# Attention steps in twos on TensorE: scores of two steps, their strips, then the PV products of two steps

## The chip, the cores and the metric

The kernel runs on the eight cores of one Trainium2 chip. Two cores share one sequence of a batch of four: each holds every token of it where all are needed and has half of every tile's tokens (512 of 1,024) as its own. The cores exchange nothing. The metric is device time in microseconds of the slowest core.

## The reference

One block with adaptive layer norm: a state space layer, then attention and a mixture of experts. What the change touches is the attention, 16 heads of 8 dimensions over 1,024 keys, with a softmax:

```python
h = _layernorm(x, axis=-1) * (1 + ca) + sa
x = x + ga * _L0_attn_ref(h, ...)                 # state space layer
h = _layernorm(x, axis=-1) * (1 + cb) + sb
x = x + gb * _L0_ffn_ref(h, ...)

def _L0_ffn_ref(x, ...):
    h = x + _attention(_rmsnorm(x, ln1_w), wq, wk, wv, wo)
    return h + _moe(_rmsnorm(h, ln2_w), gate_w, w1, w2, w3)   # 8 experts, top 2

def _attention(x, wq, wk, wv, wo, num_heads=16):
    ...
    scores = jnp.einsum('bqhd,bkhd->bhqk', q, k) * scale
    probs = jax.nn.softmax(scores, axis=-1)
    out = jnp.einsum('bhqk,bkhd->bqhd', probs, v).reshape(B, S, H)
    return out @ wo.T
```

## The kernel before

The first part, up to about 180 us, is the state space layer and the projections to q, k and v. The attention follows, then eight experts for each half of a core's tokens.

Attention works in 8 units: half the own queries (256) by four heads. A unit has 8 steps, one for each tile of 128 keys, so there are 64 steps (`N`). Three engines share a step.

TensorE computes the scores of the step (`scores(n)`, L1377): four matmuls in bf16, 64 rows of contraction each, heads alternating between the lower and the upper 64 rows of the array, into PSUM banks 0 and 1 for an even step and 2 and 3 for an odd one. It may start when the exponential of step n - 2 is done. ScalarE takes the exponential of both banks at once (L1488) into a ring of four probability tiles. TensorE multiplies them by v (`with_v(n)`, L1392) two steps later (`LAG` = 2): four heads in fp32 side by side, each on 32 columns of the array with all 128 rows, eight matmuls in the profile. It accumulates in bank 6 or 7 over the unit's 8 steps.

The exponential needs the row maxima ahead of it. They come from strips: further score matmuls with queries and keys exchanged (`fill` with kind `s`, L1330), 512 columns into bank 4 or 5 by turns, whose maximum over the keys VectorE takes (L1536). A unit has 16 strips. After its last one VectorE joins the maxima and splits them into three bf16 parts (L1554 to L1566, the chain over the maxima). TensorE then adds them to q as rows of its own (kind `m`, L1338 and L1340), and VectorE copies q back (L1570). From then on the scores of that unit come out less their maximum. A unit's first scores wait for that copy.

The strips of 48 places are worked before the loop. The others are spread over the loop by `SPAN` = 55 steps: entry i of the list has the place 55 i / 79, and `at(n)` gives the entries of step n. Among them are the `m` entries, the transposes of a finished unit's output (kind `o`, L1345, from step 8 (u + 1) + 4 on), and of the first half's attention the projection and router entries (`a`, `p`, `n`, `r`). All of them use banks 4 and 5 by turns in one fixed order, and entry number n waits until the entry before the last one is read:

```python
if n >= 2:
    pe.wait_ge(strip_read, n - 1)
to = bank[:, 4 + n % 2, :]
```

VectorE reads them in the same order (`read`), with nothing else to do in the loop. TensorE runs a step as: scores of step n, the first half of the step's entries, PV of step n - 2, the second half. The four engines have no common barrier; each goes through its own list and waits for semaphores.

Of the kernel before, what the change touches and what calls it, by code (L numbers as in the profile page):

```python
# [1127 lines left out]
def attention_and_experts(nc, ctx, bank, w, keep, ssm, out):  # L1128
# [27 lines left out]
    LAG = 2  # L1156
    N = UNITS * KT
# [110 lines left out]
    def at(place):  # L1268

        return [entry for where, entry in placed if int(where) == place]  # L1270
# [4 lines left out]
    def heads_of(u):  # L1275

        return [(h, (u % QUADS * HEADS + h) // 2, h % 2) for h in range(HEADS)]

    def half_rows(odd):

        return slice(odd * P // 2, (odd + 1) * P // 2)

    def slot_of(h):

        return h % 2 * HEADS // 2 + h // 2

    def queries(u, of=slice(0, COLS)):
        return slice(half_of(u) * COLS + of.start, half_of(u) * COLS + of.stop)
# [76 lines left out]
    def tensor(pe):  # L1365
        MM = nc.tensor.matmul

        def scores(n):
            u, kt = n // KT, n % KT
            if kt == 0:  # L1370
                pe.wait_ge(strip_read, number["m", u] + 1)
            if n >= 2:
                pe.wait_ge(probs_ready, n - 1)
            else:
                ssm["banks_read"](pe, (2 * n, 2 * n + 1))
            for h, pair, odd in heads_of(u):
                last = MM(bank[:, 2 * (n % 2) + odd, h // 2 * COLS:(h // 2 + 1) * COLS],  # L1377
                          k[half_rows(odd), pair, kt * P:(kt + 1) * P], q[half_rows(odd), pair, queries(u)],
                          start=True, stop=True)
            last.then_inc(scores_ready, 1)  # L1380

        def with_v(n):

            u, kt = n // KT, n % KT
            pe.wait_ge(probs_ready, n + 1)
            if kt == 0:
                if u >= 2:
                    pe.wait_ge(o_copied, u - 1)
                else:
                    ssm["banks_read"](pe, (6 + u,))  # L1390
            for h in range(HEADS):
                last = MM(bank[32 * h:32 * h + 32, 6 + u % 2, 0:COLS], v_pad[:, kt, u % QUADS * HEADS + h, :],  # L1392
                          probs[:, n % RING, slot_of(h), :], start=(kt == 0), stop=(kt == KT - 1))
            last.then_inc(pv_done, 1)

        def up(t, e):
            n = t * NE + e
            if n == 0:

                pe.wait_ge(probs_ready, N)  # L1400
            if n >= 2:
                pe.wait_ge(hidden_ready, n - 1)
            for m, ws in enumerate((w1, w3)):
                for i in range(KB):
                    last = MM(bank[:, 2 * m + n % 2, i * BOTH * P:(i + 1) * BOTH * P],  # L1405
                              ws[:, e, i * P:(i + 1) * P], n3T[:, t, :, :].rearrange("p b s -> p (b s)"),
                              start=True, stop=True)
                last.then_inc(up_ready, 1)

        def down(t, e):  # L1410
            n = t * NE + e
            pe.wait_ge(hidden_ready, n + 1)
            if n < 2:

                pe.wait_ge(o_copied, UNITS - 1 + n)
            else:
                pe.wait_ge(added, n - 1)
            for b in range(BOTH):
                for i in range(KB):
                    last = MM(bank[:, 6 + n % 2, b * D:(b + 1) * D], hidden[:, n % 2, i, b * P:(b + 1) * P],  # L1420
                              w2[:, e, i, :], start=(i == 0), stop=(i == KB - 1))
            last.then_inc(down_ready, 1)

        for entry in first:
            fill(pe, entry)
        for n in range(N):
            scores(n)
            todo = at(n)
            for entry in todo[:len(todo) // 2]:
                fill(pe, entry)  # L1430
            if n >= LAG:
                with_v(n - LAG)
            for entry in todo[len(todo) // 2:]:
                fill(pe, entry)
        for n in range(N - LAG, N):
            with_v(n)
        for n in range(STEPS * NE):
            up(*divmod(n, NE))
            if n:
                down(*divmod(n - 1, NE))  # L1440
            for entry in at(N + n):
                fill(pe, entry)
        down(STEPS - 1, NE - 1)
# [162 lines left out]
    def vector(dve):  # L1606
# [44 lines left out]
        for n in range(STEPS * NE):  # L1651
# [6 lines left out]
            for entry in at(N + n):  # L1658
                read(dve, entry)
        add(STEPS - 1, NE - 1)  # L1660
        finish(STEPS - 1)

    return dict(sync=sync, scalar=scalar, gpsimd=gpsimd, vector=vector, tensor=tensor,
                           fill_early=lambda pe, n: fill(pe, early[n]), read_early=lambda dve, n: read(dve, early[n]))

# [135 lines left out]
```

## Time and profile before

| | us |
|---|---|
| median of three runs | 316.94 |
| the three runs | 316.28, 316.94, 324.45 |
| the profiled execution | 318.87 |
| its span on the slowest core | 317.1 |
| spans of the eight cores | 307.8 to 317.1 |
| busy on the slowest core: TensorE, VectorE, ScalarE, GpSimd | 261.0, 234.4, 164.1, 60.8 |

The profile is that of the slowest core, number 3. Times in it count from the start of its span. PE is TensorE's matmuls, PEld its weight loads, DVE VectorE, ACT ScalarE. A row of the timeline joins neighbouring instructions of one kind: its time runs from the first start to the last end, and the matmuls of two rows may overlap. In the rows the probabilities go by the name of the buffer they lie in, `seg_mix`. The granted clock is 1.00 for 2.4 GHz and 0.50 for 1.2 GHz. GpSimd and the DMA queues do nothing in the attention loop that the change touches.

### The profile page before, as it was taken

What the parts mean: (1) busy time and instruction counts of PE and PEld (TensorE: products, weight loads), DVE (VectorE), ACT (ScalarE), POOL (GpSimd) and SP (SyncE); (2) the same over time, 40 slices, a digit from 0 to 9 for tenths busy, and PEclk for the clock granted to TensorE, in tenths of its full rate; (3) what the DMA queues carried; (4) which work ended last, traced back from release to release, by engine and by line L of the source; (5) the groups of instructions that cost most, each with busy time, mean ns of one, the idle gap of its engine ahead of it and who ended that gap; (6) DMA issues with size and microseconds to landing.
All of it is one profiled execution on the core that took longest, in us unless ns stands there. A gap on an engine that the chain in (4) does not pass through costs nothing.

```text
span 317.1 us, 6563 instructions; the slowest of 8 cores (307.8 to 317.1 us)
## 1 busy us (share of the span) xinstructions
PE 261.0 (82%) x2512; PEld 150.6 (47%) x2512; DVE 234.4 (74%) x573; ACT 164.1 (52%) x293; POOL 60.8 (19%) x88
## 2 busy tenths in 40 slices
PE   1888596698498886868675689999999989999994
PEld 1665464665284452313221233333333334989993
DVE  3589969969997757797885877787879743556744
ACT  4556475178448644120310047878878878375220
POOL 9005168136608845000000000000000000000000
PEclk9997879679959977555555559999999999999999
DMA  5947000010015260103027700000000000000000
GB/s 107 233 96 142 5 12 2 0 14 4 0 15 139 58 158 0 32 25 100 21 74 212 296 0 3 2 0 3 2 0 2 2 0 2 1 2 0 20 0 17
DMA packets 26611, 14.28 MB, mean 45 GB/s; under 512 B 13300, under 2 KB 25204, under 8 KB 26196
## 3 DMA queue, kind: packets, MB, share of 16 engines
q1 hardware_dynamic: 26580, 13.86, 17.1%
q8 instruction: 20, 0.33, 0.4%
q14 instruction: 11, 0.09, 0.1%
HBM read 11.04 MB, written 3.60 MB: 46 GB/s over the span
## 4 chain that ended last, share of the span: by engine, by line
PE 45%; issue 16%; POOL 16%; DVE 12%; DMA 5%; ACT 3%; SPq 1%; DVEq 0%; POOLq 0%; ACTq 0%
PE bank L1392 9%; PE bank L1405 8%; PE bank L1330 8%; DVE row_max L1536 7%; POOL x_pad L620 7%; POOL x_to L630 5%; PE bank L1377 4%; PE bank L1420 4%; DMA k<-k_stack 2%; DMA w_in<-in_in_proj_T 2%; POOL x_ds L625 2%; POOL x_dt L613 2%; PE bank L946 1%; PE bank L1338 1%; PE bank L956 1%
## 5 line engine op out<-in xcount | busy, mean ns | idle before, releaser
L1536 DVE TENSOR_REDUCE row_max<-bank 128x1 f32<-128x512 f32 (+1 forms) x128 | 82.8, 686 | 20.2 <-PE bank L1330 18.0
L1488 ACT ACTIVATE seg_mix<-bank 128x1024 f32<-128x1024 f32 x64 | 65.2, 1027 | 38.0 <-PE bank L1377 35.4
L1330 PE MATMUL bank<-k,q 64*128 64x512 bf16 (+1 forms) x160 | 55.2, 433 | 15.5 <-DVE row_max L1536 10.4
L1392 PE MATMUL bank<-seg_mix,v 128*32 128x256 f32 x512 | 41.9, 401 | 0.2 <-ACT seg_mix L1488 0.2
L1330 PEld LDWEIGHTS bank<-k,q 64*128 64x128 bf16 x160 | 12.9, 101 | 60.0 <-DVE row_max L1536 42.1
L1377 PE MATMUL bank<-q,k 64*128 64x256 bf16 x256 | 36.8, 283 | 0.0
L763 DVE SCALAR_TENSOR_TENSOR conv<-pre,conv_w,conv 128x256 f32<-128x256 f32 x48 | 24.4, 562 | 0.0
L1615 DVE TENSOR_TENSOR seg_rhs<-seg_rhs,bank 128x512 f32<-128x512 f32 x16 | 11.0, 687 | 17.2 <-ACT seg_rhs L1473 16.6
L620 POOL TENSOR_TENSOR x_pad<-rows,dt 32x256 f32<-32x256 f32 x32 | 21.8, 680 | 2.0
L1473 ACT ACTIVATE seg_rhs<-bank 128x512 f32<-128x512 f32 x16 | 9.6, 597 | 22.5 <-PE bank L1405 22.4
L1420 PEld LDWEIGHTS bank<-x_to,seg_rhs 128*128 128x128 f32 x128 | 16.6, 191 | 1.1 <-DVE seg_rhs L1615 0.3
L1420 PE MATMUL bank<-x_to,seg_rhs 128*128 128x128 f32 x128 | 17.0, 276 | 0.0
L1392 PEld LDWEIGHTS bank<-seg_mix,v 128*32 128x32 f32 x512 | 10.3, 109 | 14.1 <-issue 10.2
L1377 PEld LDWEIGHTS bank<-q,k 64*128 64x128 bf16 x256 | 12.8, 96 | 8.1 <-ACT seg_mix L1488 1.6
L1405 PE MATMUL bank<-n3T,x_pad 128*128 128x256 f32 x64 | 16.6, 383 | 0.0
L1405 PE MATMUL bank<-n3T,xc 128*128 128x256 f32 x64 | 16.4, 379 | 0.0
L630 POOL TENSOR_TENSOR x_to<-x_dt,decays 32x256 f32<-32x256 f32 (+2 forms) x24 | 16.3, 699 | 0.0
L809 DVE TENSOR_TENSOR seg_mix<-seg_mix,cb_block 128x512 f32<-128x512 f32 x16 | 11.4, 710 | 2.8 <-ACT cb_block L500 2.2
L1405 PEld LDWEIGHTS bank<-n3T,xc 128*128 128x128 f32 x64 | 12.2, 190 | 1.6
L636 POOL TENSOR_TENSOR state<-state,decays 128x256 f32<-128x256 f32 x8 | 5.0, 629 | 40.8 <-PE bank L1016 40.8
L946 PE MATMUL bank<-hT,w_in 128*128 128x256 f32 x32 | 11.7, 511 | 0.3 <-DVE dt_v L697 0.3
L1405 PEld LDWEIGHTS bank<-n3T,x_pad 128*128 128x128 f32 x64 | 10.9, 191 | 1.2 <-issue 0.4
(204 smaller groups left out, 450.5 us busy)
## 6 DMA issues: line engine op xcount, KB each, us to landing
k<-k_stack SPq DMA_DIRECT2D x4, 512.0 KB, 5.7
q<-q_stack SPq DMA_DIRECT2D x4, 256.0 KB, 3.8
x_pad<-in_w_T SPq DMA_DIRECT2D x1, 1024.0 KB, 6.0
xc<-in_w_T SPq DMA_DIRECT2D x1, 1024.0 KB, 8.0
x_to<-in_w_T SPq DMA_DIRECT2D x1, 1024.0 KB, 9.7
seg_rhs<-in_neg_delta SPq DMA_DIRECT2D x4, 192.0 KB
k_stack<-qk_part SPq DMA_DIRECT2D x4, 192.0 KB, 2.2
x_all<-in_u_own SPq DMA_DIRECT2D x1, 512.0 KB, 6.3
```

Of the source, the lines that this page charges most:

```text
L620: last = POOL.tensor_tensor(x_pad[own, s, :, k * HP:(k + 1) * HP], x_rows[own], spread(dt[own, of, heads], HP), ALU.mult)
L630: last = POOL.tensor_tensor(as_heads(x_to[before, s, k, :]), as_heads(x_dt[before, s, :]), spread(decays[before, of, TO_BLOCK + k, heads], ...
L763: V.scalar_tensor_tensor(out=conv[:, n, :], in0=taps, scalar=conv_w[:, n, k:k + 1], in1=conv[:, n, :], op0=ALU.mult, op1=ALU.add).then_inc ...
L809: V.tensor_tensor(mix[:, n % RING, :].rearrange("p (h l) -> p h l", h=HALF), seg[:, n % RING, :].rearrange("p (h l) -> p h l", h=HALF), re ...
L946: last = MM(bank[:, at, j * G * P:(j + 1) * G * P], w_in[:, XBC0 + n * P:XBC0 + (n + 1) * P], hT[:], start=True, stop=True)
L1330: last = MM(to[:, i * (end - begin):(i + 1) * (end - begin)], q[half_rows(odd), pair, queries(of, slice(t * P, (t + 1) * P))], k[half_rows ...
L1377: last = MM(bank[:, 2 * (n % 2) + odd, h // 2 * COLS:(h // 2 + 1) * COLS], k[half_rows(odd), pair, kt * P:(kt + 1) * P], q[half_rows(odd), ...
L1392: last = MM(bank[32 * h:32 * h + 32, 6 + u % 2, 0:COLS], v_pad[:, kt, u % QUADS * HEADS + h, :], probs[:, n % RING, slot_of(h), :], start= ...
L1405: last = MM(bank[:, 2 * m + n % 2, i * BOTH * P:(i + 1) * BOTH * P], ws[:, e, i * P:(i + 1) * P], n3T[:, t, :, :].rearrange("p b s -> p (b ...
L1420: last = MM(bank[:, 6 + n % 2, b * D:(b + 1) * D], hidden[:, n % 2, i, b * P:(b + 1) * P], w2[:, e, i, :], start=(i == 0), stop=(i == KB - 1))
L1488: A(probs[:, n % RING, :, :].rearrange("p h s -> p (h s)"), bank[:, 2 * (n % 2):2 * (n % 2) + 2, :].rearrange("p k s -> p (k s)"), ACT.Exp ...
L1536: V.tensor_reduce(row_max[:, of, r, t * HEADS + heads.start:t * HEADS + heads.stop:heads.step], frm.rearrange("p (h s) -> p h s", h=len(he ...
```

## The change

The loop goes over even n. TensorE issues the scores of steps n and n + 1, then the first half of the two steps' entries taken together, then the PV products of steps n - 2 and n - 1, then the second half. The lists of ScalarE and VectorE, the order of the entries, the banks and all waits stay as they are.

```diff
@@ -1423,13 +1423,16 @@
 
         for entry in first:
             fill(pe, entry)
-        for n in range(N):
+
+        for n in range(0, N, 2):
             scores(n)
-            todo = at(n)
+            scores(n + 1)
+            todo = at(n) + at(n + 1)
             for entry in todo[:len(todo) // 2]:
                 fill(pe, entry)
             if n >= LAG:
                 with_v(n - LAG)
+                with_v(n + 1 - LAG)
             for entry in todo[len(todo) // 2:]:
                 fill(pe, entry)
         for n in range(N - LAG, N):
```

By the places, the entries of a pair fall ahead of and behind its PV products so (pairs 0 to 54, named by their even step): one ahead and two behind in 17 pairs, two and two in 12, 20, 28, 36, 44 and 52, one and one in 14 and 30, two and three in 40, two and one in 42, none and one in 54. Before, a step has one or two entries, and a step with one has it behind PV.

## Rows read from the trace of the kernel before

**Rows 1.** Busy time by stretch of the attention loop: span, engines with instructions, PEclk, DMA share.

```profile
core 3: us, PE busy (x) PEld busy (x) DVE busy (x) ACT busy (x) POOL busy (x), PEclk, DMA share, GB/s
185.00:190.00 5.00, 5.00 (x41) 1.79 (x44) 3.53 (x10) 2.06 (x3) 0.00 (x0) 0.50 0.00 0
190.00:195.00 5.00, 5.00 (x60) 1.84 (x60) 3.65 (x10) 4.02 (x4) 0.00 (x0) 0.94 0.00 0
...
200.00:222.00 22.00, 21.38 (x245) 8.01 (x241) 17.60 (x37) 18.17 (x20) 0.00 (x0) 1.00 0.01 2
257.00:268.00 11.00, 10.66 (x137) 4.11 (x137) 3.64 (x21) 8.89 (x11) 0.00 (x0) 1.00 0.01 1
```

**Rows 2.** Waits in the loop, 183 to 262 us: total, times, longest.

```profile
ACT seg_mix L1488 <- PE bank L1377: 15.4, 21, 1.7
PEld bank L1330 <- DVE row_max L1536: 10.4, 22, 0.8
```

**Rows 3.** Timeline of TensorE over two steps: start, duration, instruction.

```profile
203.66 0.39 PE L1330 MATMUL bank<-k,q 64*128 64x512 bf16 x1
...
204.20 0.64 PE L1392 MATMUL bank<-seg_mix,v 128*32 128x256 f32 x8
204.77 0.39 PE L1330 MATMUL bank<-k,q 64*128 64x512 bf16 x1
...
205.31 0.64 PE L1392 MATMUL bank<-seg_mix,v 128*32 128x256 f32 x8
205.94 0.39 PE L1330 MATMUL bank<-k,q 64*128 64x512 bf16 x1
```

**Rows 4.** Timeline of VectorE in the same stretch and through a chain.

```profile
205.20 1.89 DVE L1536 TENSOR_REDUCE row_max<-bank 128x1 f32<-128x512 f32 x3 [0.41 <-PE bank L1330]
207.47 1.29 DVE L1536 TENSOR_REDUCE row_max<-bank 128x1 f32<-128x512 f32 x2 [0.39 <-PE bank L1330]
...
209.81 1.28 DVE L1536 TENSOR_REDUCE row_max<-bank 128x1 f32<-128x512 f32 x2
```

**Rows 5.** Timeline of TensorE at the end of the loop, where strips are over.

```profile
257.18 0.27 PE L1338 MATMUL bank<-q,ident_h 128*128 128x256 bf16 x1 [1.26 <-DVE max_rows L1566]
...
257.71 0.39 PE L1377 MATMUL bank<-q,k 64*128 64x256 bf16 x4
...
258.61 0.39 PE L1377 MATMUL bank<-q,k 64*128 64x256 bf16 x4
258.93 0.64 PE L1392 MATMUL bank<-seg_mix,v 128*32 128x256 f32 x8
...
266.10 1.07 PE L1392 MATMUL bank<-seg_mix,v 128*32 128x256 f32 x16
...
267.90 0.48 PE L1405 MATMUL bank<-n3T,x_pad 128*128 128x256 f32 x1
```

**Rows 6.** Timeline of ScalarE at the end of the loop.

```profile
258.15 3.77 ACT L1488 ACTIVATE seg_mix<-bank 128x1024 f32<-128x1024 f32 x4 [1.74 <-PE bank L1377]
...
264.42 2.85 ACT L1488 ACTIVATE seg_mix<-bank 128x1024 f32<-128x1024 f32 x3 [0.24 <-PE bank L1377]
```

**Rows 7.** Timeline: strip of step 12, lone strip ahead of PV, strip of step 54.

```profile
199.85 0.39 PE L1330 MATMUL bank<-k,q 64*128 64x512 bf16 x1
...
213.49 0.39 PE L1330 MATMUL bank<-k,q 64*128 64x512 bf16 x1
213.80 0.64 PE L1392 MATMUL bank<-seg_mix,v 128*32 128x256 f32 x8
...
254.75 0.39 PE L1330 MATMUL bank<-k,q 64*128 64x512 bf16 x1
```

**Rows 8.** The chain that ended last, at the low clock: start, duration, piece.

```profile
185.03 0.54 PE bank L1377 x4
...
186.00 1.01 PE bank L1392 x8
...
190.84 0.21 PE bank L1338
```

## Prediction

> **What bounds the kernel now.** I read the busy time by stage first, then the waits inside the attention loop, then the order of TensorE's and VectorE's instructions step by step. The loop of 64 steps fills the span from about 183 to 268 us. The granted clock is 0.50 there until 190 and 1.00 soon after, and TensorE is busy 21.38 of 22 us in a stretch of its middle, VectorE 17.60, ScalarE 18.17 [rows 1]. That alone would make TensorE the bound. The waits say how narrow it is: strips wait for VectorE's maxima (10.4 us, 22 times), and ScalarE waits for scores (15.4 us) [rows 2].
>
> TensorE's order shows why. A strip and the scores of a step start at 203.66, PV at 204.20, the next strip at 204.77: 0.54 + 0.57 = 1.11 us a step. The strip at 205.94 may go only when the strip of 204.77, two before it, has been read, for there are two strip banks. It starts 1.17 us after that strip and 0.63 after PV at 205.31 instead of 0.57 [rows 3]. So a strip bank comes back 1.17 us after its filling began, and today a strip waits 0.06 us for it, because scores and PV lie between. VectorE shows what the 1.17 is: its read starts at 205.20, 0.43 us after the strip, and the other 0.74 us are the read and its signal [rows 3, 4]. Reads in a row come every 0.63 us (1.89 for three, less the overlap). At a unit's last strip the chain over the maxima comes in: of 207.47 to 209.81, 1.08 us are beyond two reads [rows 4].
>
> ScalarE's exponentials are not the bound: where no strips stand around them four in a row take 3.77 us and three 2.85, so one adds 0.92 [rows 6].
>
> **The change, part by part.** No instruction is added or removed, and no DMA is issued in the loop by TensorE's function. Only TensorE's order changes; VectorE and ScalarE keep theirs.
>
> *Switches saved.* Scores alone take 0.32 us to the start of PV, PV 0.57 to the next start (258.61 to 258.93, 204.20 to 204.77 [rows 3, 5]). The two PV steps that stand together at the end take 1.07 us from first start to last end, a single one 0.64, so the second adds 0.43 [rows 5]. At the low clock scores take 0.54 and PV 1.01 [rows 8]. Both grow by what streams: 0.22 and 0.44, which leaves 0.10 and 0.13 us that belong to the switch from one to the other. A pair of steps saves one switch each way: 0.10 + 0.14 = 0.24 us. Two PV steps together cost 0.57 + 0.43 = 1.00 to the next start. The Trainium skill's TensorEngine Tiling page (Key Properties) says that a change of tiling mode drains TensorE; the rows of the two adjacent PV steps agree, and by that rule alone 32 pairs would give 7.7 us back.
>
> *Strips crowded together.* In twos the order round a boundary is: PV, PV, the pair's last strips, scores, scores, the next pair's first strips, PV, PV. By the planner's places most pairs hold three strips, one ahead of the PV products and two behind. I count time from the last strips of one pair to those of the next (a join).
>
> - Two strips, then one (11 of the 21 joins from pair 10 to pair 52). The first two start at 0 and about 0.1 and both scores are issued by 0.65 (0.22 for the strips, 2 x 0.22 for the scores). The next strip needs the bank of the first: 1.17. So TensorE stands for some 0.5 us, with both PV steps, the two strips behind them and the next scores queued behind it. A lone strip ahead of PV takes 0.31 (213.49 to 213.80 [rows 7]; I use 0.32). Then 1.00 for the PV steps: 1.17 + 0.32 + 1.00 = 2.49. Today three strips and two steps take 2.28 (203.66 to 205.94).
> - Two, then two (5 joins). The second waiting strip needs the second read: 0.43 + 0.63 + 0.74 = 1.80, + 0.32 + 1.00 = 3.12.
> - One, then one (1 join). No wait: 0.22 + 0.43 + 0.32 + 1.00 = 1.97.
> - Four joins with a chain or the entry that adds the maxima (`m`, 0.53 us to the next scores, 257.18 to 257.71 [rows 5]). Pairs 18 to 20: the read of the strip ahead starts 0.80 before the join and the chain follows it, so the join's two strips are read from 0.90 and 1.53 on; the output transpose needs the first bank (1.64), `m` the second (2.27), then 0.55 + 1.00: 3.82. Pairs 30 to 32: the chain lets the strip ahead be read from 0.27 on, its bank is back at 1.01, then `m` and PV: 2.54. Pairs 40 to 42: the last strip waits until about 1.65 for the projection's bank and is read from 2.23; chain and the next strip's read end at 2.23 + 0.63 + 1.08 + 0.74 = 4.67, where `m` may start, behind PV. Pairs 42 to 44: `m` is read back after about 1.45 (an estimate: the strip's 1.17 and the longer filling), + 0.32 + 1.00 = 2.77. Together 13.80.
>
> The sum is 11 x 2.49 + 5 x 3.12 + 1.97 + 13.80 = 58.8 us. The same joins take 254.75 - 199.85 = 54.9 today [rows 7]. So these 42 steps lose 3.9 us. Bounds: a lone strip lies between 0.22 (its streaming, as two scores) and 0.43 us ahead of PV, on 16 joins, -1.6 to +1.8 us.
>
> *The end.* From the last strips of pair 52 to the last PV step is 267.90 - 254.75 = 13.15 today, of which TensorE stands for the last chain until 257.18 [rows 5, 7]. In twos the last chain ends 1.06 + 0.63 + 1.08 after the last strips began, so the last `m` starts at 2.85 with two steps' work already done, against one. After it the 0.53 of `m`, 0.44 to the first exponential (257.71 to 258.15 [rows 5, 6]), eight exponentials at 0.92, the output copy and the small exponential (0.6 together, an estimate), and about 0.75 for the last exponential's tail and PV: 12.5. This gains 0.6; between 0 and 1.5.
>
> *The start.* Pairs 0 to 10 run partly at the low clock. Today the third unit's `m` starts at about 190.8 [rows 8]. In twos two PV steps of 1.01 + 0.88 precede the unit's last strip, its maxima and chain follow, and two more PV steps stand ahead of that `m`; with the same joins it is done about 0.5 us later against equal work, and the next unit's `m` adds as much. I take +1.0, between -1 (only switches saved) and +2.5 (each of five joins loses 0.5).
>
> The sum: +3.9 - 0.6 + 1.0 = +4.3 us. The profiled execution took 318.87 us at a span of 317.1, so its span becomes 321.4 and its time 323.2; it lies 1.9 over the median of 316.94. I put the difference on the median: 321.2, rounded to 321.
>
> Where the gain would go: the 0.24 a pair is real, but TensorE spends it, and more, standing at the first strip of the next pair. ScalarE's wait does not lengthen the chain, as two exponentials (1.84 us) fit into a join of 2.49. The Trainium skill's TensorEngine Tiling page (PSUM Bottleneck) warns that a faster TensorE does not speed up the emptying of PSUM; the strip banks are this kernel's case of it.
>
> **Rivals.**
>
> *Faster: the switches are the whole story.* If the wait for the bank stayed hidden, a join of two and one strips would take 0.65 + 0.32 + 1.00 = 1.97, and 32 pairs would save 0.24 each: 7.7 us, 309. For it speaks that TensorE is busy over 95% in the middle and that two PV steps side by side do cost less. Against it stands 204.77 to 205.94: the bank's return takes 1.17 us already today, and the twos leave only 0.65 us of work to cover it. It decides if the bank came back within 0.65 + 0.3 us. This is also where the page's rule on drains alone would land. Chance 0.07.
>
> *No change: the two cancel.* If the first strip in a crowded pair can be read sooner, since VectorE is idle when it arrives, so that the bank is back after 0.95, a join equals today's 2.28: with the end's gain 316 to 317. VectorE is idle today too when the strip of 204.77 arrives, which speaks against it. Chance 0.16.
>
> *Much slower: the low clock lasts longer.* The clock of this core rises at about 190 us, in the loop's denser part [rows 1]. If standing at strips delays that, each step at the low clock costs about 0.54 + 1.01 against 0.32 + 0.57, 0.66 us more; six steps more are 4 us, so 325. Against it: stands of over 1 us (257.18, after 1.26 us idle) today leave the clock at 1.00 for the stretch [rows 1, 5]. It decides from four steps on. Chance 0.15.
>
> **How the numbers follow.** My forecast, the crowded strips, has 0.62: 321, its own range 318.5 to 323.5 from the bounds above. The range that should hold 8 in 10 runs from 316.5, which takes in most of the cancelling case, to 325, which takes in most of the late clock. Two per cent, about what a measurement of this kernel can tell from no change, is 6.3 us: faster means below 310.6, slower above 323.3. Faster: nearly all of the first rival, 0.06. Slower: a sixth of the forecast (0.10) and nearly all of the late clock (0.14), 0.24. The rest, 0.70, is within 2%.
>
> **What would show it.** In the changed profile PV should appear as 16 matmuls in 1.07 us. The first strip after two scores should stand some 0.5 us for VectorE's `row_max` in 11 joins, and the start of one pair to the next be 2.49 us where three strips lie in it. VectorE's share in the middle should fall. If the strip starts right after the scores, the forecast falls and the time is near 309. If the joins are as said but the time differs, look at the start and at the clock.

## The result, and the profile after

| | before | in twos |
|---|---|---|
| median of five runs, us | 316.28 | 321.10 |
| ratio of time, 95% interval | 1 | 1.0169 (1.0116 to 1.0223) |
| span of the profiled execution, slowest core, us | 317.1 (core 3) | 319.0 (core 7) |
| attention loop, mean of eight cores, us | 85.8 | 90.4 |

The change makes the kernel 1.7% slower, or 4.8 us between the medians. Some runs are disturbed, with a lower granted clock on one die; the ratios leave them out, and so does a loop mean given for four cores, but the medians do not. The loop counts here from the start of the first exponential to the first expert matmul. It takes 85.5 to 86.1 us on the eight cores before and 90.3 to 90.9 after: the loss of 4.65 us lies in the loop, on every core alike. The spans of the two slowest cores differ less (1.9 us), since core 7 reaches the loop at 179.50 and core 3 before at 181.83, ahead of anything the change touches.

The busy time by stretch, where the loop is dense (same columns as [rows 1]):

```profile
213.00:235.00 22.00, 19.08 (x240) 8.24 (x232) 16.96 (x34) 16.86 (x20) 0.00 (x0) 1.00 0.01 2
```

TensorE falls from 21.38 of 22 us [rows 1] to 19.08, VectorE from 17.60 to 16.96, ScalarE from 18.17 to 16.86. No engine is nearer to its limit: time is lost to waiting. The waits of the loop say for what (183 to 272 us; before in [rows 2]):

```profile
ACT seg_mix L1491 <- PE bank L1377: 24.7, 27, 2.8
PEld bank L1330 <- DVE row_max L1539: 16.6, 37, 0.6
```

Strips wait 37 times for VectorE's maxima instead of 22, 16.6 us instead of 10.4, and ScalarE waits 24.7 us for scores instead of 15.4. TensorE's timeline shows the place, here two joins of the core in the middle of the loop, which answer to [rows 3]:

```profile
211.35 0.39 PE L1330 MATMUL bank<-k,q 64*128 64x512 bf16 x2
211.58 0.60 PE L1377 MATMUL bank<-q,k 64*128 64x256 bf16 x8
212.52 0.39 PE L1330 MATMUL bank<-k,q 64*128 64x512 bf16 x1 [0.35 <-DVE row_max L1539]
212.84 1.07 PE L1392 MATMUL bank<-seg_mix,v 128*32 128x256 f32 x16
213.84 0.39 PE L1330 MATMUL bank<-k,q 64*128 64x512 bf16 x2
...
218.83 0.39 PE L1330 MATMUL bank<-k,q 64*128 64x512 bf16 x2
219.05 0.60 PE L1377 MATMUL bank<-q,k 64*128 64x256 bf16 x8
220.00 0.44 PE L1345 MATMUL bank<-ident,o_sb 128*128 128x128 f32 x2 [0.34 <-DVE row_max L1539]
220.60 0.39 PE L1330 MATMUL bank<-k,q 64*128 64x512 bf16 x1 [0.16 <-DVE row_max L1539]
220.91 1.07 PE L1392 MATMUL bank<-seg_mix,v 128*32 128x256 f32 x16
221.92 0.39 PE L1330 MATMUL bank<-k,q 64*128 64x512 bf16 x2
```

The two strips at 211.35 and the scores of two steps follow each other closely; then the next strip waits until 212.52, 1.17 us after the first of the two, and PV, now 16 matmuls in 1.07 us, starts 0.32 later. The join is 213.84 - 211.35 = 2.49 us. The 0.35 in the brackets is the idle time after the modelled end of the last scores; since those were issued TensorE has stood longer. The second join has two entries ahead of PV: the second waits for the second read, 220.60 is 1.77 after 218.83, and the join is 3.09 us. VectorE meanwhile waits longer between its reads:

```profile
211.77 1.89 DVE L1539 TENSOR_REDUCE row_max<-bank 128x1 f32<-128x512 f32 x3 [0.63 <-PE bank L1330]
214.27 1.89 DVE L1539 TENSOR_REDUCE row_max<-bank 128x1 f32<-128x512 f32 x3 [0.61 <-PE bank L1330]
```

Three maxima in 1.89 us, then 0.6 us of nothing to read, because the next strips stand behind PV. In [rows 4] these pauses are 0.41 and 0.39 us.

The end of the loop, TensorE (before in [rows 5]):

```profile
256.22 0.39 PE L1330 MATMUL bank<-k,q 64*128 64x512 bf16 x2
...
256.98 1.07 PE L1392 MATMUL bank<-seg_mix,v 128*32 128x256 f32 x16
259.23 0.27 PE L1338 MATMUL bank<-q,ident_h 128*128 128x256 bf16 x1 [1.18 <-DVE max_rows L1569]
...
260.62 0.61 PE L1377 MATMUL bank<-q,k 64*128 64x256 bf16 x8 [0.79 <-DVE q L1573]
...
269.85 1.13 PE L1405 MATMUL bank<-n3T,x_pad 128*128 128x256 f32 x4
```

TensorE stands 1.18 us for the last chain, as before, and then another 0.79 us at 260.62, for VectorE's copy of q. In [rows 5] the scores at 257.71 follow the `m` at once: they belong to a step of the old unit. In twos both of those steps are over already, and the next scores are the new unit's, which need the copy.

ScalarE's exponentials at the end keep their pace (0.92 in [rows 6]):

```profile
261.06 2.85 ACT L1491 ACTIVATE seg_mix<-bank 128x1024 f32<-128x1024 f32 x3 [2.25 <-PE bank L1377]
...
265.35 3.88 ACT L1491 ACTIVATE seg_mix<-bank 128x1024 f32<-128x1024 f32 x4 [0.16 <-PE bank L1377]
```

### The profile page after: what moved, and what is told of

Same layout as the page of the kernel before. It is cut to its first block, busy times and chain, and to the rows that moved or that the text cites. A ratio compares the mean times of both kernels' runs of the same rounds, so it can differ in the third digit from the quotient of the medians.

```text
span 319.0 us, 6563 instructions; the slowest of 8 cores (311.1 to 319.0 us)
## 1 busy us (share of the span) xinstructions
PE 253.3 (79%) x2512; PEld 153.5 (48%) x2512; DVE 234.1 (73%) x573; ACT 162.0 (51%) x293; POOL 61.2 (19%) x88
## 4 chain that ended last, share of the span: by engine, by line
PE 37%; DVE 20%; issue 16%; POOL 16%; DMA 5%; ACT 3%; SPq 2%; DVEq 0%; POOLq 0%; ACTq 0%
DVE row_max L1539 12%; PE bank L1330 8%; PE bank L1405 8%; PE bank L1392 8%; POOL x_pad L620 7%; POOL x_to L630 5%; PE bank L1420 4%; DMA k<-k_stack 2%; DMA x_all<-in_u 2%; POOL x_ds L625 2%; POOL x_dt L613 2%; DVE conv L763 1%; PE bank L1377 1%; PE bank L1338 1%; ACT seg_mix L1491 1%
## 5 line engine op out<-in xcount | busy, mean ns | idle before, releaser
L1491 ACT ACTIVATE seg_mix<-bank 128x1024 f32<-128x1024 f32 x64 | 62.8, 1025 | 44.9 <-PE bank L1377 44.9
L1330 PE MATMUL bank<-k,q 64*128 64x512 bf16 (+1 forms) x160 | 49.7, 434 | 20.8 <-DVE row_max L1539 14.6
L1330 PEld LDWEIGHTS bank<-k,q 64*128 64x128 bf16 x160 | 10.9, 100 | 59.1 <-DVE row_max L1539 48.0
L1392 PE MATMUL bank<-seg_mix,v 128*32 128x256 f32 x512 | 35.1, 393 | 0.1
L1377 PE MATMUL bank<-q,k 64*128 64x256 bf16 x256 | 22.5, 284 | 1.6 <-DVE q L1573 0.8
L1618 DVE TENSOR_TENSOR seg_rhs<-seg_rhs,bank 128x512 f32<-128x512 f32 x16 | 11.0, 687 | 17.2 <-ACT seg_rhs L1476 16.6
L1392 PEld LDWEIGHTS bank<-seg_mix,v 128*32 128x32 f32 x512 | 13.5, 110 | 13.1 <-issue 6.6
L1420 PEld LDWEIGHTS bank<-x_to,seg_rhs 128*128 128x128 f32 x128 | 16.6, 191 | 1.1 <-DVE seg_rhs L1618 0.3
L1405 PE MATMUL bank<-n3T,x_pad 128*128 128x256 f32 x64 | 16.6, 383 | 0.0
L956 PE MATMUL bank<-dta,sums 128*128 128x64 f32 x56 | 11.1, 380 | 0.9 <-ACT conv L469 0.9
```

The lines of the kernel that those rows point to most:

```text
L956: last = MM(bank[:, 1, k * GH:(k + 1) * GH], sums[:, k, :], dta[:, :, 0, :], start=True, stop=True)
L1330: last = MM(to[:, i * (end - begin):(i + 1) * (end - begin)], q[half_rows(odd), pair, queries(of, slice(t * P, (t + 1) * P))], k[half_rows ...
L1491: A(probs[:, n % RING, :, :].rearrange("p h s -> p (h s)"), bank[:, 2 * (n % 2):2 * (n % 2) + 2, :].rearrange("p k s -> p (k s)"), ACT.Exp ...
```

## The experiments

My theory: the twos save switches on TensorE, but they push the strips of a pair together, and with two strip banks the third has to wait for a read. Rivals: the order itself costs the time, by crowding the scores or by starving ScalarE; or the switches decide.

**Cheap reads.** VectorE reads 64 of each strip's 512 columns, in the kernel before and in the changed one, so that a bank comes back sooner:

```diff
-            ... frm.rearrange("p (h s) -> p h s", h=len(heads)), AXX, ALU.max)
+            ... frm.rearrange("p (h s) -> p h s", h=len(heads))[:, :, 0:64 // len(heads)], AXX, ALU.max)
```

> The kernel before, with VectorE's strip maximum taken over 64 of a strip's 512 columns (the rest of the maximum is left out). The bank is back some 0.45 us sooner. Theory (the twos lose by waiting for a strip bank): today's order hardly waits for strips, so only the 0.06 us waits and part of the stands at the chains go: 2 to 4 us less than before, 312 to 314. Rival (the twos lose by the order itself on TensorE or by starving ScalarE): the same here.

> The changed kernel with the same cheap maximum (64 of 512 columns, the rest left out). Theory: the first strip after two scores no longer stands; a join of two and one strips falls from 2.49 to about 1.9 us, one of two and two from 3.09 to about 2.2; the kernel ends 3 to 6 us below the kernel before with the same cheap reads, about 308. Rival: the order itself costs the time, so it stays some 4 us above the cheap kernel before, 317.

Measured against the kernel before: 0.9542 (0.9500 to 0.9584), median 302.54 us, for the order of before, and 0.9448 (0.9397 to 0.9499), 300.41 us, for the twos. Both times lie far below what I expected, since the strips ahead of the loop get cheaper too, which I had left out; so the loop alone is the fair number. It falls from 85.8 to 81.1 us by ones (cores 4 to 7), more than the 2 to 4 us that I gave it, and from 90.4 to 79.5 in twos. The sign turns: with the wait gone the twos are ahead, by 1.6 us in the loop. That speaks for the theory. It is less than the 3 to 6 us that I expected, and TensorE's timeline shows why:

```profile
188.16 0.39 PE L1330 MATMUL bank<-k,q 64*128 64x512 bf16 x2
188.39 0.60 PE L1377 MATMUL bank<-q,k 64*128 64x256 bf16 x8
188.87 0.39 PE L1330 MATMUL bank<-k,q 64*128 64x512 bf16 x1
189.19 1.07 PE L1392 MATMUL bank<-seg_mix,v 128*32 128x256 f32 x16
190.19 0.39 PE L1330 MATMUL bank<-k,q 64*128 64x512 bf16 x1
190.19 1.01 PE L1377 MATMUL bank<-q,k 64*128 64x256 bf16 x8
```

The strip at 188.87 comes 0.71 us after the two, and the join is 2.03 us. But in the next one the eight score matmuls take 1.01 us from first to last instead of 0.60: the second step's scores now wait for ScalarE, whose exponentials follow each other without a pause there. From 184 to 206 us of this core TensorE is busy for 21.11 of 22 us, ScalarE for 19.49 and VectorE for 7.73: with the wait gone, little is left to gain.

**A third strip bank.** All maxima are taken. While one unit's PV bank fills, the other unit's lies idle from its copy on; strips may go there. The part that chooses a bank for each entry is not shown, and the comments stand for what is cut from their lines:

```diff
-        if n >= 2:
-            pe.wait_ge(strip_read, n - 1)
-        to = bank[:, 4 + n % 2, :]
+        before_it = user_before.get(n, n - 2)
+        if before_it >= 0:
+            pe.wait_ge(strip_read, before_it + 1)
+        if n in pv_copied: ...              # the idle PV bank has been copied
+        to = bank[:, strip_bank(n), :]      # 4, 5, or the idle one of 6 and 7
...
+                if u in pv_strips:          # a unit's first PV: strips in its bank are read
+                    pe.wait_ge(strip_read, pv_strips[u] + 1)
```

> The changed kernel with a third strip bank wherever the other unit's PV bank lies idle (three joins of four in a unit); all maxima are taken. Theory: in those joins the third strip waits for nothing, a join of two and one falls from 2.49 to about 2.0, two and two from 3.09 to about 2.6; some 5 to 7 us less than the changed kernel, 314 to 316, no slower than the kernel before. Rival (order or ScalarE): no change, about 321.

> The kernel before with the same third strip bank. Theory: it has only its 0.06 us waits and part of the stands at the chains to give: 0 to 2 us less than before. Rival: the same.

The twos with the third bank: 0.9896 (0.9857 to 0.9935), median 312.70 us, loop 83.3. That is some 8 us less than the twos alone, more than the 5 to 7 expected, and the loop is 7.2 us shorter. Both kinds of join stand in its timeline:

```profile
195.56 0.39 PE L1373 MATMUL bank<-k,q 64*128 64x512 bf16 x2
195.79 0.60 PE L1420 MATMUL bank<-q,k 64*128 64x256 bf16 x8
196.22 0.38 PE L1373 MATMUL bank<-k,q 64*128 64x512 bf16 x1
196.53 1.07 PE L1437 MATMUL bank<-seg_mix,v 128*32 128x256 f32 x16
197.53 0.39 PE L1373 MATMUL bank<-k,q 64*128 64x512 bf16 x1
...
199.74 0.39 PE L1373 MATMUL bank<-k,q 64*128 64x512 bf16 x2
...
200.91 0.39 PE L1373 MATMUL bank<-k,q 64*128 64x512 bf16 x1 [0.35 <-DVE row_max L1584]
```

With a bank free the third strip starts 0.66 us after the first and the join takes 1.97 us, the sum of the pieces without a wait. Where the PV bank is in use the third strip is back at 1.17 us. The order of before gains too: 0.9882 (0.9837 to 0.9927), 313.62 us, loop 82.5. The loop is 3.3 us shorter, where I had expected 0 to 2 us in all. Part of it comes from entries that had stood for a bank at a chain over the maxima, here in the kernel before:

```profile
210.55 0.44 PE L1345 MATMUL bank<-ident,o_sb 128*128 128x128 f32 x2 [0.62 <-DVE row_max L1536]
...
241.90 0.28 PE L1338 MATMUL bank<-q,ident_h 128*128 128x256 bf16 x1 [0.67 <-DVE row_max L1536]
```

With the third bank TensorE stands for 0.30 us at most ahead of the last chain (core 2). The rest of the 3.3 us I did not trace.

With three banks in both orders the twos lose 0.7 us of loop instead of 4.65, so nearly all of the loss hangs on the strip banks. The 0.7 goes with the clock: on five of the eight cores of the twos the granted clock falls again after the stands at the loop's end (core 0: 0.50 from 250.4 to 253.6 us), and they take 83.4 to 83.6 us. The other three take 82.9; by ones the two cores whose clock rises as late as theirs (7.6 to 8.2 us after the first exponential) take 83.0 and 83.1.

**Each half of the change alone.** Scores in twos with PV apart, against the kernel before:

```diff
-        for n in range(N):
+        for n in range(0, N, 2):
             scores(n)
-            todo = at(n)
+            scores(n + 1)
+            todo = at(n) + at(n + 1)
...
-            for entry in todo[len(todo) // 2:]:
+            for entry in todo[len(todo) // 2:][:1]:
+                fill(pe, entry)
+            if n >= LAG:
+                with_v(n + 1 - LAG)
+            for entry in todo[len(todo) // 2:][1:]:
                 fill(pe, entry)
```

PV in twos with the scores apart, against the changed kernel:

```diff
             scores(n)
-            scores(n + 1)
             todo = at(n) + at(n + 1)
             for entry in todo[:len(todo) // 2]:
                 fill(pe, entry)
+            scores(n + 1)
             if n >= LAG:
                 with_v(n - LAG)
                 with_v(n + 1 - LAG)
```

> Scores in twos, PV apart again: scores, scores, strips ahead, PV, one strip, PV, the other strips. Theory (the wait for a strip bank): no strip stands in a join of two and one; its time is the sum of the pieces, 0.65 for the strip and both scores, 0.32 + 0.57 + 0.32 + 0.57 for lone strips and single PV steps, 2.43 instead of 2.49; one of two and two 2.95 instead of 3.09. About 1.5 us less than the changed kernel, 319 to 320. Rival (the crowding of scores or ScalarE costs the time): as the changed kernel, 321.

> PV in twos, the scores apart: scores, the strips ahead, scores, PV, PV, the strips behind. The number of switches between scores and PV is that of the changed kernel. Theory: the first strip still waits 1.17 us for the bank, and now the second scores come behind the wait: joins of 2.71 and 3.34 instead of 2.49 and 3.09, 3 to 4 us more than the changed kernel, 324 to 325. Rival (the switches or the side-by-side scores decide): as the changed kernel, 321, or less.

PV alone is the slowest of all: 1.0281 (1.0230 to 1.0331), which is 325 us at the 316.3 of the kernel before; loop 95.6. It has the same number of switches as the changed kernel. Its join:

```profile
215.20 0.39 PE L1330 MATMUL bank<-k,q 64*128 64x512 bf16 x2
215.43 0.38 PE L1377 MATMUL bank<-q,k 64*128 64x256 bf16 x4
216.37 0.39 PE L1330 MATMUL bank<-k,q 64*128 64x512 bf16 x1 [0.56 <-DVE row_max L1539]
...
216.91 1.07 PE L1392 MATMUL bank<-seg_mix,v 128*32 128x256 f32 x16
217.91 0.39 PE L1330 MATMUL bank<-k,q 64*128 64x512 bf16 x2
```

The strip waits the same 1.17 us with less work in between, the second scores come behind it, and the join is 2.71 us, as expected. So the switches do not decide. The loop is 5.2 us longer than the changed kernel's, where 3 to 4 were expected, and part of that is the clock: on cores 1, 4, 5 and 6 it falls to 0.50 once more inside the loop, and they take 96.0 to 97.3 us. The other four take 94.8 to 94.9, 4.5 us more than the changed kernel.

Scores alone: 1.0119 (1.0086 to 1.0152), 319.83 us, loop 88.5. The interval overlaps that of the changed kernel (1.0116 to 1.0223); the loop is 1.9 us shorter than its 90.4. That is about what was expected, but not by the expected pieces:

```profile
205.14 0.39 PE L1330 MATMUL bank<-k,q 64*128 64x512 bf16 x1
...
205.90 0.64 PE L1392 MATMUL bank<-seg_mix,v 128*32 128x256 f32 x8
206.47 0.39 PE L1330 MATMUL bank<-k,q 64*128 64x512 bf16 x1
206.79 0.64 PE L1392 MATMUL bank<-seg_mix,v 128*32 128x256 f32 x8
207.36 0.39 PE L1330 MATMUL bank<-k,q 64*128 64x512 bf16 x1
207.36 1.09 PE L1377 MATMUL bank<-q,k 64*128 64x256 bf16 x8
```

No strip stands in the first join, and it takes 2.22 us instead of my 2.43, as strip, scores and strip take 0.76 us to the first PV where the pieces give 0.97. In the join from 207.36 on the second scores stand for ScalarE instead (1.09 us for eight matmuls), which has a unit's output copied in between. Here the rival has a part: scores in twos make ScalarE's delays felt.

**The end of the loop.** The strips over 53 steps instead of 55 bring the last `m` into pair 52, behind its PV products, so that two steps of the old unit lie between it and the scores that need it:

```diff
-    SPAN = 55
+    SPAN = 53
```

> The changed kernel with the strips spread over 53 steps instead of 55, so that the last unit's maxima are added behind the PV products of pair 52 and not right ahead of the scores that need them. Theory of the loop's end (scores of step 56 stand 0.79 us for the copy of q, after 1.18 us for the chain): 1 to 2.5 us less than the changed kernel, 319. Rival (ScalarE's exponentials set the end): the same, 321.

> Third strip bank and 53 steps together, in twos. Theory: the two gains are in different places and add: 1 to 2.5 us less than with the third bank alone, 310 to 311, about 2% less than the kernel before. Rival: the denser strips wait for VectorE in the middle and nothing is gained, 313.

The twos with 53 steps: 1.0083 (1.0051 to 1.0115), 319.91 us, loop 89.6, so 0.9 us shorter, a little under the 1 to 2.5 expected. Its end:

```profile
258.48 0.27 PE L1338 MATMUL bank<-q,ident_h 128*128 128x256 bf16 x1 [0.41 <-DVE max_rows L1569]
...
259.01 0.61 PE L1377 MATMUL bank<-q,k 64*128 64x256 bf16 x8
```

The stand for the chain falls from 1.18 to 0.41 us and the one for the copy is gone. With the third bank: 0.9852 (0.9810 to 0.9895), 311.90 us, loop 81.7, 1.6 us shorter than with the third bank alone. Some 0.6 us of this go with the clock, which falls again on no core here: cores whose clock rises as late (7.8 to 7.9 us after the first exponential) take 82.0 us against 82.9.

**The best order with these.** Single steps with both changes, and twos in all pairs but the one that starts a unit's PV:

> The order of before (steps one by one) with the third strip bank and the strips over 53 steps. Shows what the twos themselves add where the bank seldom holds TensorE. Theory: in single steps the end's two stands are mostly covered, so 53 steps give 0 to 1 us against 55: 312 to 313, a little above the twos with the same two changes (311.9). Rival: the order by ones gains as much from 53 steps as the twos did and is no slower than they are.

> Third bank, 53 steps, and twos everywhere but in one pair of each unit, the one whose PV products start a new unit, for which no third bank is free: there scores, PV, strips, scores, PV, strips. Theory: that join falls from 2.49 to 2.28 us, in six units: 1.0 to 1.5 us less than with twos throughout, 310 to 311. Rival: the switches that come back (0.24 us a pair) use up the gain: 312.

Single steps: 0.9914 (0.9885 to 0.9943), 314.05 us, loop 83.2, which is 0.7 us longer than with 55 steps, where I had expected it to be 0 to 1 us shorter; by ones the denser strips only cost. The mixed order: 0.9866 (0.9819 to 0.9913), 312.09 us, loop 82.1, no gain over twos throughout (81.7). Its changed join did fall to 2.28 us, but the next one, with the chain, grew by as much. The best of all is twos with the third bank and 53 steps, 1.5% under the kernel before. Its interval overlaps that of single steps with the third bank and 55 steps (0.9882). So the loop (81.7 against 82.5) shows that the twos bring something once banks suffice, and the time does not.

## Why the prediction was right, and which steps were off

The forecast was 321 us; the median is 321.1. In the loop of the two profiled cores +4.3 us was forecast and 90.35 - 86.07 = 4.28 came. That both agree so closely is luck: the interval of the ratio allows a loss of 3.7 to 7.1 us, the median of before moved from 316.94 to 316.28 us with two more runs, and in the loop the errors of three parts cancel. The parts are cut at the last strips of pair 10 and of pair 52, from the first exponential to the first expert matmul (267.90 before, which the prediction calls the last PV step):

| part, us | forecast | measured |
|---|---|---|
| start, pairs 0 to 10 | +1.0 | 18.27 - 18.02 = +0.25 |
| joins, pair 10 to 52 | +3.9 (58.8) | 58.45 - 54.90 = +3.55 |
| end | -0.6 (12.5) | 13.63 - 13.15 = +0.48 |

- *Switches saved* held. Two PV steps are 16 matmuls in 1.07 us throughout, 1.00 to the next start, and the third bank's join without a wait is the 1.97 that the first rival gave.
- *Strips crowded together* held in size. Joins of two and one take 2.49 (forecast 2.49), of two and two 3.09 (3.12), the chain joins 3.75, 2.55, 4.71, 2.78 (3.82, 2.54, 4.67, 2.77). The join of one and one was mis-sized: 1.76 instead of 1.97; the strip and the scores start there at the same moment, 203.35 (rows below), where the sum put them one after the other. That the loss shrinks from 4.65 to 0.7 us of loop when both orders have a third bank shows the cause.
- *The end* failed: the term had 0.53 us from `m` to the next scores, as in [rows 5]. They started 260.62 - 259.23 = 1.39 us after it. I carried a spacing over from an order in which the old unit's scores come next, and did not ask which wait of `scores` the new neighbour brings. The last `m` also started 3.01 us after the last strips instead of 2.85.
- *The start* was mis-sized: +0.25 instead of +1.0. The term let the `m` of the third unit and that of the next come 0.5 us later each. After the first exponential the one came 189.20 - 179.50 = 9.70 us instead of 190.78 - 181.83 = 8.95, with four PV steps done instead of three; the other 14.23 instead of 14.09, with six done instead of seven. What each cost against equal work stays open. The two PV steps ahead of them at the low clock took 1.86 us, near the 1.89 of the sum:

```profile
184.02 1.93 PE L1392 MATMUL bank<-seg_mix,v 128*32 128x256 f32 x16
185.88 0.61 PE L1330 MATMUL bank<-k,q 64*128 64x256 bf16 x4
...
187.81 1.07 PE L1392 MATMUL bank<-seg_mix,v 128*32 128x256 f32 x16
```

- *The rivals.* The wait was not hidden (first rival), and the bank did not come back sooner although VectorE was idle (second): 1.17 us in every join of two and one. The low clock at the start did not last longer (third): the two PV steps at 187.81, 8.3 us after the first exponential, take 1.07 us already, against about 190, 8.2 us after it, before [rows 1]. But this rival has a small part at the loop's end. On core 3 the stands of 1.18 and 0.79 us come as on core 7, and the granted clock then falls (same columns as [rows 1]):

```profile
258.90:262.20 3.30, 3.30 (x32) 1.16 (x26) 0.00 (x0) 2.18 (x3) 0.00 (x0) 0.50 0.00 0
```

  Two PV steps take 1.94 us there, and its loop 90.9 us, 0.6 more than on the others. So the stand at 257.18 that left the clock at 1.00, on which the prediction relied, was no safe sign.

## What to carry to other kernels

Grouping steps of one kind saves the switches between kinds, but it also takes away the work that lay between two uses of a small buffer. Price the return of that buffer (here 1.17 us from fill to fill) against the work left between its uses (here 0.65) before pricing the switches. A stand can cost more than its length: where one came late in the loop, the granted clock fell after it on one core of eight in the changed kernel and on five with the third bank. When an order moves, look up anew what the instruction next to each entry waits for; a spacing read from the old order belongs to its old neighbour.

## What the runs showed that I had not expected

- A strip and scores side by side cost less than one after the other: one strip, the scores of two steps and another strip took 0.76 us up to PV in TensorE's timeline of the changed kernel, where the pieces in a row give 0.97. The first strip and the scores start at the same moment; that this is because they use different halves of the array's rows was not tested:

```profile
203.35 0.39 PE L1330 MATMUL bank<-k,q 64*128 64x512 bf16 x1
203.35 0.71 PE L1377 MATMUL bank<-q,k 64*128 64x256 bf16 x7
203.80 0.38 PE L1330 MATMUL bank<-k,q 64*128 64x512 bf16 x1
...
204.11 1.07 PE L1392 MATMUL bank<-seg_mix,v 128*32 128x256 f32 x16
```

- The third bank helps the order by ones as well, by 3.3 us of loop: besides the 0.06 us of the plain steps there were stands of 0.62 and 0.67 us at the chains over the maxima.
- With cheap reads TensorE and ScalarE are busy for 21.11 and 19.49 of 22 us: the engines of this loop lie so near each other that relieving one soon uncovers the next.
